# Two halves of a forward transform put next to each other, with a second buffer for the transposed input

### What does this kernel compute?

```python
h = layer_norm(x @ fc0_w + fc0_b, ln0_g, ln0_b)
for i in range(4):
    x1 = spectral_conv(h, w1, w2)      # rfft2, 12 + 12 modes along x, 12 along y, mixed by weights, irfft2
    x2 = einsum('bchw,oc->bohw', h, conv_w[i]) + conv_b[i]
    h = layer_norm(x1 + x2, ln_g[i], ln_b[i])
    if i < 3:
        h = gelu(h)
h = gelu(h @ fc1_w + fc1_b); h = gelu(h @ fc2_w + fc2_b); h = h @ fc3_w + fc3_b
```

### What was edited?

The second half of h is turned into the buffer `xsq[:, 0]` (which so far held only the input of the transform along x, `xt`, and the hidden layer of the head) in place of `hturn`. Its waits follow: no longer for the first half's transform along y of the same group, but for the transform along x of the group before it and for the head. TensorE's order is changed: both halves of the transform along y stand in a row, ahead of the first half of the variance and of the inverse along x. VectorE's and ScalarE's order is not changed.

```diff
+    ht_two = [ht[:], xsq[:, 0].rearrange("p (a b c) -> p a b c", b=2, c=C)]
...
-                               ht[32 * quad:32 * quad + 32, :, yh, 8 * cq:8 * cq + 8].rearrange("p x c -> p c x"),
+                               ht_two[ip][32 * quad:32 * quad + 32, :, yh, 8 * cq:8 * cq + 8]
+                               .rearrange("p x c -> p c x"),
...
             if turning:
                 forward_y(u - 1, 0)
+                forward_y(u - 1, 1)
             elif last:
                 hidden(u - 1, 0)
             if now:
                 variance(u, 0)
             if following:
                 inverse_x(u + 1, 0)
-            if turning:
-                forward_y(u - 1, 1)
-            elif last:
+            if last and not turning:
                 hidden(u - 1, 1)
...
             need(dve, h_done, 2 * u + ip + 1)
-            need(dve, fy_mm, 2 * f + ip)
-            need(dve, m3_mm, 4 * heads(u))
-            v.transpose(ht[:].rearrange("p a b c -> p (a b c)"),
+            need(dve, fy_mm, 2 * f - 1 + ip)
+            if ip == 0:
+                need(dve, m3_mm, 4 * heads(u))
+            else:
+                need(dve, fx_mm, f)
+                need(dve, m2_mm, 2 * NSTEP * heads(u))
+            v.transpose(ht_two[ip].rearrange("p a b c -> p (a b c)"),
```

### What did one profiled run look like?

One profiled execution on the slowest core, in us unless ns is written; L12 is line 12 of the kernel. 1 busy time (PEld: TensorE's weight loads), 2 busy tenths in 40 slices (PEclk: granted clock), 3 DMA queues, 4 the chain that ended last, 5 costly groups with the idle time before them and its releaser, 6 DMA issues. The chain is left out here.

```text
span 5447.1 us, 197095 instructions
## 1 busy us (share of the span) xinstructions
PE 4383.3 (80%) x92266; PEld 2030.9 (37%) x92266; DVE 3009.9 (55%) x2938; ACT 3198.1 (59%) x2536; POOL 576.2 (11%) x164
## 2 busy tenths in 40 slices
PE   6778777888888888888888888888888888856776
PEld 1334343322344443222444442222444433215555
DVE  6777776223777764225677672227666752245554
ACT  4445455777555557776555568775555668743222
POOL 1111111001111111001111110001111110000000
PEclk8778788998788888998888889987888889967555
DMA  2333333100333332001323331002333320002100
GB/s 48 121 118 105 107 98 106 44 7 13 83 109 95 98 102 76 12 7 36 110 81 96 110 89 55 10 8 78 84 103 101 85 85 29 3 19 83 35 23 16
DMA packets 372350, 366.17 MB, mean 67 GB/s; under 512 B 248942, under 2 KB 307694, under 8 KB 370158
## 3 DMA queue, kind: packets, MB, share of 16 engines
q1 hardware_dynamic: 371566, 353.94, 22.6%
HBM read 246.89 MB, written 106.95 MB: 65 GB/s over the span
## 5 line engine op out<-in xcount | busy, mean ns | idle before, releaser
L836 POOL TENSOR_TENSOR xsq<-h 128x2048 f32<-128x2048 f32 x160 | 576.0, 3600 | 4163.9 <-ACT h L848 4163.9
L848 ACT ACTIVATE h<-ps,cb 128x2048 f32<-128x2048 f32 x320 | 630.8, 1971 | 490.6 <-PE ps L463 449.3
L706 DVE TENSOR_TENSOR h<-ps,h 128x1024 f32<-128x1024 f32 x640 | 738.6, 1217 | 239.2 <-PE ps L483 239.2
L738 DVE STREAM_TRANSPOSE hturn<-h 128x2048 f32<-128x2048 f32 x256 | 590.7, 2307 | 401.5 <-PE ps L522 250.0
L860 ACT ACTIVATE h<-h,bet,gam 128x2048 f32<-128x2048 f32 x320 | 670.7, 2096 | 202.4 <-DVE h L706 202.4
L522 PE MATMUL ps<-hturn,dft_y 32*32 32x256 f32 x16384 | 630.5, 604 | 120.8 <-DVE hturn L738 80.7
L463 PEld LDWEIGHTS ps<-idft_y,zturn 28*64 28x64 f32 x32768 | 543.2, 193 | 378.4 <-issue 378.1
L463 PE MATMUL ps<-idft_y,zturn 28*64 28x64 f32 x32768 | 594.1, 297 | 71.1 <-issue 70.2
L889 ACT ACTIVATE xsq<-ps,b 128x1024 f32<-128x1024 f32 x512 | 541.7, 1109 | 45.1 <-PE ps L584 44.5
L596 PE MATMUL ps<-xsq,f 128*64 128x512 f32 x2048 | 502.3, 612 | 80.5 <-ACT hturn L899 55.7
L483 PE MATMUL ps<-rstd,selb 32*128 32x512 bf16 x1280 | 280.1, 467 | 284.5 <-DVE h L706 261.1
(11 more groups left out here) (152 smaller groups left out, 4231.0 us busy)
## 6 DMA issues: line engine op xcount, KB each, us to landing
mix_w<-scr_w SPq DMA_DIRECT2D x336, 384.0 KB, 4.3
scr_x<-xs SPq DMA_DIRECT2D x128, 288.0 KB, 3.6
xm<-scr_x SPq DMA_DIRECT2D x512, 72.0 KB, 2.2
scr_y<-ym SPq DMA_DIRECT2D x96, 384.0 KB, 5.8
yx<-scr_y SPq DMA_DIRECT2D x512, 72.0 KB
mix_w<-in_l_mix SPq DMA_DIRECT2D x48, 384.0 KB, 4.1
scr_w<-mix_w SPq DMA_DIRECT2D x48, 384.0 KB, 2.6
scr_p<-pos_s SPq DMA_DIRECT2D x8, 1024.0 KB, 3.9
```

The source lines that it names most:

```text
L706: v.tensor_tensor(hv, ps[:, 4 + 2 * (j % 2):6 + 2 * (j % 2), :], hv, ALU.mult).then_inc(z_done, 1)
L738: v.transpose(ht[:].rearrange("p a b c -> p (a b c)"), h[b][:, g, 2 * ip:2 * ip + 2].rearrange("p a w n -> p (a w n)")).then_inc(ht_done, 1)
L836: nc.gpsimd.tensor_tensor(sq, hv, hv, ALU.mult).then_inc(sq_half, 1)
L848: s.activation(h[b][:, g, :, w, :], ps[:, 0:4, :], ACT.Identity, bias=cb[:, k:k + 1]).then_inc(y_cp, 1)
```

### How fast was the old version?

| | |
|---|---|
| median of 3 runs | 5441.36 us (5440.59 to 5455.79) |
| the profiled execution's own time | 5448.84 us |
| its span | 5447.1 us |
| mean granted TensorE clock | 0.831 of full speed |
| TensorE matmul busy | 4383.3 us (80%) |
| VectorE busy | 3009.9 us (55%) |
| ScalarE busy | 3198.1 us (59%) |
| turn of h (L738), VectorE | 256 of 2.31 us; 250.0 us of idle time before them end with the forward transform along y (L522) |
| turn ahead of the transform along x (L746), VectorE | 128 of 2.32 us; 189.5 us of idle time before them end with L522 |
| turn of the inverse's result (L755), VectorE | 256 of 1.21 us; 212.7 us of idle time before them end with the inverse along x (L556) |

### What happened to the run time?

The kernel now needs 1.2% more time.

The changed kernel took 5512.43 us in the median of four runs (5498.58 to 5527.94), the kernel before 5443.62 us beside it (5440.59 to 5455.79). The ratio is 1.0123, with a 95% interval of 1.0092 to 1.0154: slower by about 69 us. In a later series the same kernel took 5511.79 us beside 5446.76 us (ratio 1.0128, 1.0109 to 1.0148). The profiled execution, the slowest of the four, has a span of 5526.2 us and a mean granted clock of 0.822; TensorE is busy for 4387.3 us (79%), as before (4383.3 us). So no work was added, but waits.

A forecast was written before the change was run, and what follows sets the result against it. It took the path through both y halves, sum, inverse and VectorE's turn of its result, ahead of the turn for x, as the bound. +78, +4 and -20 gave +62, taken as +45 for granted clock: 5486 us, range 5430 to 5525.

The forecast's parts named there:

- The plain cycles: Cycles with forward transform and following inverse: x-transform starts at T+7.9 (T: first y half's end), 0.65 us later; 0.75 counted each.
- 1.2 us for stretches at the lower clock: In cycles with both transforms, at the lower clock, what is added is about 1.2 us.
- In the 24 cycles of stage 0 ... -20: Cycles without an inverse: the squaring chain lets the x-transform end at about T+7.9 instead of T+8.8, -20 us.
- Some of the added waits may come back as granted clock: Whole kernel: some added waits return as granted clock (mean 0.831), so +45 us is taken in place of +62.
- The cycles with mixing work: Not priced apart: counted among the 104 cycles with both transforms at 0.75 us each.
- four where fresh weights are centred: Four cycles that also centre fresh weights behind VectorE's delayed turn lose about 1 us more each, +4 us.
- ScalarE's late square "within this time": ScalarE's squaring (1.92 us) starts 2.24 us later and holds up the second sum by 1.3 us, within the x-transform's delay.
- all 104 cycles with both transforms: 26 of 40 cycles, 104 in all, have a forward transform and following inverse: 104 x 0.75 = +78 us, before the +4.

### Why was the prediction right?

The prediction said 5486 us (5430 to 5525) and slower; the kernel took 5512 us, 1.2% slower. Direction and main cause hold. Several terms of its sum do not. Their errors have both signs and cancel in part, and that the time lies within the range is in part luck.

The main cause is TensorE's new order together with VectorE's old one. By putting both halves of the forward transform along y in a row, the change puts the first sum of squares for the norm's variance and the inverse along x behind them. VectorE turns the inverse's result before it turns the input of the x-transform (the forward transform along x). The first of these turns had been hidden in VectorE's wait for the second half; now it lies on the path, and VectorE's idle time ahead of it rose from 212.7 to 765.2 us. With VectorE's two turns swapped the kernel took 5462 us in place of 5512. With the second buffer but TensorE's old order it took 5381 us against 5454 us before. So the buffer is worth 73 us, and the order costs 131 us.

**The plain cycles: the mechanism held, the size was too high.** These are the 56 cycles of the tokenizer's pipeline with a forward transform and a following inverse, and without mixing work. The prediction had the x-transform start 0.65 us later; it starts 0.55 us later in the medians (15.67 us into the cycle, 15.12 before). But the cycles grew by only 0.44 us in the mean (0.38 in a second profile), where 0.75 had been taken: 24 and 21 us in place of 42. It had counted 1.2 us for stretches at the lower clock, which did not show in the mean.

**"In the 24 cycles of stage 0 ... -20": this step failed.** Stage 0 is the input projection, whose cycles have a forward transform but no inverse behind it. The prediction judged these cycles by the x-transform, which does come a little earlier there (medians of the 16 cycles without mixing work beside them: 14.98 us into the cycle, 15.16 before). But they end with the spreading of the norm, which waits for the statistics, and those start later: 15.85 us into the cycle against 15.03, since the first sum, ScalarE's square, the second sum and ScalarE's estimate of the reciprocal root stand in a chain behind both halves. The clock went with it: over these cycles the granted clock had a mean of 0.74 before and of 0.70 after. The 24 cycles took 548.2 us against 545.1, so +3 in place of -20. With the first sum moved between the halves they took 525.1 us, at a granted clock of 0.74: the 20 us were there, behind the squaring chain.

**"Some of the added waits may come back as granted clock", -17: it did not come.** The mean granted clock rather fell: it was 0.822 in one profile after and 0.829 in another, 0.831 before; in no run of the changed kernel was it above 0.829.

**The cycles with mixing work: the sum is near, by luck.** The 24 mixing cycles and the 24 ahead of them were taken at 0.75 us each, with about 1 us more in four where fresh weights are centred, 40 us in all. They gave 43 and 32 us in two profiles, but otherwise than said: the cycles ahead lost only 6, the mixing ones 36.8 and 25.5. Two causes show that the prediction did not name. VectorE's copy of a mixing result stands behind its delayed turn, and TensorE's wait for it rose from 38.7 to 56.7 us; with VectorE's two turns swapped it fell to 13.5. And TensorE stands still in the middle of runs of matmuls with nothing to wait for that the profile shows: 67.6 us in the mixing cycles, 47.9 before. How much of the slowdown this second one makes stays open: with the weight loads cut to 16 of 128 partitions in both kernels the difference between them was 53 us in place of 65 to 69, and runs of one kernel differ by more than these 12 to 16 us.

**ScalarE's late square "within this time": right for the cycles with an inverse, but only just.** The wait of the second sum for it shows, 1.28 us where 1.3 had been foreseen. Taking it away alone (the first sum between the two halves) gave 5520 us, beside 5512 us for the unaltered change, and plain cycles of 23.55 us beside 23.28 us, so in these cycles it was hidden. With VectorE's two turns swapped it is what stands next: there the x-transform starts straight behind the second sum and the second inverse. In stage 0 it was not hidden, which is the step that failed above.

The outcome lies 26 us above the predicted value. For all 104 cycles with both transforms the count was too high (+82 against +67 and +53 in two profiles), and that was more than made up by the 20 us of stage 0 and the 17 us of granted clock that never came.

### What carries over to other kernels?

A second buffer and a new order are two changes: price and try them apart, as here one was worth -1.35% and the other ate it nearly twice over. When work is moved on one engine, read the fixed order of the engine that consumes it: a short instruction that was hidden in a wait (here 1.25 us of VectorE) comes onto the path once its input comes later than that of the instruction behind it. And judge a cycle by the wait that ends last in it, not by the stage that the change touches.

### What did the runs show of the hardware?

TensorE stood still for 103 us in the tokenizer before and 130 us after, up to 3 us at a time, where the profile shows nothing that it waited for; 102 and 121 us of this lie inside unbroken runs of like matmuls. In the one stretch looked at closely it went on when the transfers ended, and with the weight transfers thinned such time fell by half in passes two to four (84.9 to 42.3 us in the kernel before). That it waits for its own instructions, held up behind data in the DMA engines, fits this, but was only argued: the profile counts 708 packets and 11.60 MB on the queue of kind "instruction", 16.4 KB each.

The Trainium skill's page "Runtime: NRT & Kernel Launch", section "Instruction fetch mechanics", says that an engine's instructions are refilled in 16 KiB blocks by a DMA queue of its own while the present ones run, and that the cost of crossing from one block to the next is mostly hidden. The size of the packets agrees. Whether the cost is hidden here no run isolates. Thinning the weight loads made the kernel before faster by 60 us (5454 to 5394), though in neither kernel did TensorE wait for a weight load directly; 43 us of that are idle time of the kind described.
